# One decoder layer: tokens carry residual, weight and number into their expert slots, and the experts finish and scatter the rows

**Profile.** One profiled execution on the slowest core, in us unless ns is written; L12 is line 12 of the kernel. 1 busy time (PEld: TensorE's weight loads), 2 busy tenths in 40 slices (PEclk: granted clock), 3 DMA queues, 4 the chain that ended last, 5 costly groups with the idle time before them and its releaser, 6 DMA issues. The chain is left out here.

```text
span 2745.9 us, 65663 instructions
## 1 busy us (share of the span) xinstructions
PE 2553.2 (93%) x17680; PEld 2018.1 (73%) x17680; DVE 1703.4 (62%) x6410; ACT 1692.0 (62%) x4624; POOL 1430.1 (52%) x1429
## 2 busy tenths in 40 slices
PE   7979999999999999999999999999999999869920
PEld 6867777777777777777777777777777777659920
DVE  3336666666666666666666666666666666535556
ACT  3336666666666666666666666666666666546623
POOL 1135555555555566655555555566555555400057
PEclk9989999999999999999999999999999999979965
DMA  7531111111111111111111111111111110043156
GB/s 260 206 108 41 45 44 44 44 40 43 43 42 43 42 43 43 42 41 39 41 41 41 41 41 41 40 41 41 41 41 40 40 38 28 14 165 138 62 156 219
DMA packets 132896, 178.37 MB, mean 65 GB/s; under 512 B 56117, under 2 KB 79040, under 8 KB 130670
## 3 DMA queue, kind: packets, MB, share of 16 engines
q1 hardware_dynamic: 119790, 155.30, 17.8%
q0 software_dynamic: 6144, 12.37, 1.5%
q10 hardware_dynamic: 6912, 10.10, 1.0%
HBM read 128.38 MB, written 53.74 MB: 66 GB/s over the span
## 5 line engine op out<-in xcount | busy, mean ns | idle before, releaser
L1241 POOL TENSOR_SCALAR prob<-prob,inv_total 128x333 f32<-128x333 f32 x512 | 593.6, 1159 | 773.0 <-DVE inv_total L1011 773.0
L1005 DVE CUSTOM_DVE_ANT_0 masked<-score,mask_add 128x333 f32<-128x333 f32 x1024 | 475.7, 502 | 579.0 <-PE score L708 564.7
L895 ACT ACTIVATE prob<-masked,low 128x333 f32<-128x333 f32 x1024 | 576.0, 565 | 257.2 <-DVE low L1005 257.2
L902 ACT ACTIVATE prob_t<-prt 128x384 f32<-128x384 f32 x1024 | 475.9, 494 | 277.1 <-PE prt L731 275.2
L731 PE MATMUL prt<-consts,prob 128*128 128x128 f32 x3072 | 466.3, 274 | 2.2 <-POOL prob L1241 1.8
L744 PE MATMUL score<-prob_t,v_s 128*64 128x256 f32 (+1 forms) x3072 | 388.6, 387 | 1.0 <-ACT prob_t L902 0.7
L731 PEld LDWEIGHTS prt<-consts,prob 128*128 128x128 f32 x3072 | 355.0, 141 | 25.6 <-issue 3.1
L708 PE MATMUL score<-k_s,q_s 64*128 64x333 f32 x2048 | 361.3, 469 | 0.0
L1215 POOL TENSOR_SCALAR mask_add<-mask_in 128x1024 bf16<-128x1024 uint8 x256 | 272.6, 1065 | 21.6
L744 PEld LDWEIGHTS score<-prob_t,v_s 128*64 128x64 f32 (+1 forms) x3072 | 198.1, 136 | 109.8 <-issue 0.9
L1016 DVE TENSOR_SCALAR prob<-prob,inv_total 128x333 f32<-128x333 f32 x512 | 237.5, 464 | 18.1
(11 more groups left out here) (197 smaller groups left out, 5817.7 us busy)
## 6 DMA issues: line engine op xcount, KB each, us to landing
mask_in<-in_mask SPq DMA_DIRECT2D x128, 256.0 KB, 2.7
v_s<-gv_dram SPq DMA_DIRECT2D x64, 154.0 KB
k_s<-gk_dram SPq DMA_DIRECT2D x256, 38.5 KB, 1.7
gk_dram<-gk_out ACTq DMA_DIRECT2D x40, 231.0 KB, 3.9
gv_dram<-gv_out SPq DMA_DIRECT2D x16, 512.0 KB, 3.2
x_t_in<-in_x_t SPq DMA_DIRECT2D x32, 256.0 KB, 2.6
f_t_in<-in_f_t SPq DMA_DIRECT2D x32, 256.0 KB, 3.9
x_in<-in_x SPq DMA_DIRECT2D x32, 256.0 KB, 3.7
```

Source lines behind the costliest of these rows:

```text
L895: act.activation(prob[:, m, 0:NK], masked[:, m, :], ACT.Exp, bias=low[:, c:c + 1], scale=-1.0, accum_out=total[:, c:c + 1]).then_inc(prob_ ...
L902: act.activation(prob_t[:, i, :, t * P:t * P + P], prt[m % 2][:, 0:PW].rearrange("p (k q) -> p k q", k=3), ACT.Copy).then_inc(prob_t_ready, 1)
L1005: dve.tensor_tensor_reduce(masked[:, m, :], score[m][:, 0:NK], mask_add[:, c % (4 * RING), :], -SCALE, 3e38, ALU.add, ALU.min, low[:, c:c ...
L1241: pool.tensor_scalar(prob[:, m, 0:NK], prob[:, m, 0:NK], inv_total[:, c:c + 1], None, ALU.mult).then_inc(pool_weighted, 1)
```

**Old kernel.**

| what | value |
|---|---|
| median of 3 runs (lowest, highest) | 2749.13 us (2744.77, 2749.61) |
| profiled execution: time, span | 2747.69 us, 2745.9 us |
| busy share PE, DVE, ACT, POOL | 93%, 62%, 62%, 52% |
| slots zeroed: 16 writes of 256 KB | issued from 147.5 us |
| indirect gather of 128 rows, to landing | 3.4 us median |
| indirect scatter of 128 tokens, to landing | 2.5 us median |
| POOL TENSOR_SCALAR 128x333, mean | 1159 ns |
| stretch 1000 to 2000 us: POOL waits before that instruction | 336.4 us for 230 |
| loads of one expert: slots 512 KB, wi 1024 KB, wo 1024 KB, to landing | 3.9, 5.9, 8.2 us median |

**Computes.**

```python
x = _layernorm(x + linear_attention(x))
x = _layernorm(x + cross_attention(x, ...))
# _L0_ffn_ref
residual = tokens                                   # 8192 x 256
tokens = _layer_norm(tokens, ln_gamma, ln_beta)
logits = tokens @ gate_weight.T
probs = softmax(logits); top1 = argmax(logits)
rank = ...                                          # place among the tokens of the same expert
keep = rank < CAPACITY                              # 512
weight = probs[top1] * keep
slot = where(keep, rank, 0)
dispatch = zeros((E, CAPACITY, H)).at[top1, slot].add(tokens * keep[:, None])
h = gelu(einsum('ech,ehi->eci', dispatch, wi))
expert_out = einsum('eci,eih->ech', h, wo)
combined = weight[:, None] * expert_out[top1, slot]
out = residual + combined
x = _layernorm(out)
```

**Modification.** A slot row is now 514 floats: token, x2, half the weight, and the token's number. The slots are filled ahead with zeros and a number beyond the last token. A dropped token's result, x2 normalised, is computed by GpSimd (`bases`) in step 4 of each period and stored for all tokens to the output, where x2 was stored to DRAM before; experts overwrite the rows of kept tokens. The experts multiply, add, normalise and scatter finished rows; their next load waits for the output products of the expert two before. `combine` is removed. `all_experts` and `following` are as before.

```diff
-ROUTER_CHAIN = 17
+ROW = 2 * C + 2
+BEYOND = 1e5
+ROUTER_CHAIN = 16
-        x2_dram = dram("x2_dram", [B, P, TT, C])
-        slots_dram = dram("slots_dram", [E * CAP, C])
-        rows_dram = dram("rows_dram", [E * CAP, C])
+        slots_dram = dram("slots_dram", [E * CAP, ROW])
...
-        experts(nc, io, consts, slots_dram, rows_dram)
-        combine(nc, io, weight, gather_at, half_pow, x2_dram, rows_dram)
+        experts(nc, io, consts, half_pow, slots_dram)
...
             def store(b):
-                sp.wait_ge(x2_ready, b + 1)
+                sp.wait_ge(base_ready, b + 1)
                 stand(sp, sp_stood)
-                sp.dma_start(batch_of(x2_dram, b), x2[:, :, :]).then_inc(x2_stored, 16)
+                sp.dma_start(batch_of(io["out"], b), base[:, :, :]).then_inc(base_stored, 16)
...
             for n in range(ZEROED):
-                sp.dma_start(slot_rows[n], tok[:, :, :].rearrange("p t c -> p (t c)")).then_inc(slots_zeroed, 16)
+                sp.dma_start(slot_rows[n], flat(row)).then_inc(slots_zeroed, 16)
...
             def attended(r, link):
 
-                dve.wait_ge(x2_free, r + 1)
+                dve.wait_ge(rows_free, r + 1)
+                dve.wait_ge(slots_zeroed, 16 * ZEROED)
+                wait(dve, scattered, 32 * r)
                 dve.wait_ge(rstd_ready, r + 1)
                 normalise(x2, z2, mv, rstd, x2_ready)
                 dve.wait_ge(x2_ready, r + 1)
-                moments(x2, r_stats, r_mv, r_var, link, r_var_ready)
+                moments(x2, r_stats, r_mv, None, link, None)
+                dve.tensor_scalar(r_var[:, 0, :], r_mv[:, :, 1], EPS_LN, None, ALU.add)
+                dve.tensor_scalar(r_var[:, 1, :], r_mv[:, :, 1], EPS_LN / 4, None, ALU.add).then_inc(r_var_ready, 1)
...
+                dve.tensor_scalar(row_weight, p_top[:, :], 0.5, None, ALU.mult)
+                link(dve.tensor_copy(row_token, token[:, :]))
+                link(dve.tensor_scalar(token[:, :], token[:, :], float(S), None, ALU.add))
...
-                link(dve.scalar_tensor_tensor(out=kept_rank[:, :], in0=rank[:, :], scalar=float(CAP), in1=rank[:, :],
-                                              op0=ALU.is_lt, op1=ALU.mult))
...
-                link(dve.tensor_copy(gather_at[:, bass.ds(r * TT, TT)], slot_f[:, :]))
-                link(dve.scalar_tensor_tensor(out=weight[:, bass.ds(r * TT, TT)], in0=rank[:, :], scalar=float(CAP),
-                                              in1=p_top[:, :], op0=ALU.is_lt, op1=ALU.mult))
...
+            def bases(r):
+
+                pool.wait_ge(rows_free, r + 1)
+                pool.wait_ge(x2_ready, r + 1)
+                pool.wait_ge(r_rstd_ready, r + 1)
+                stand(pool, pool_stood)
+                for t in range(TT):
+                    last = pool.tensor_scalar(base[:, t, :], x2[:, t, :], r_mv[:, t, 0:1], r_rstd[:, 1, t:t + 1],
+                                              ALU.subtract, ALU.mult)
+                last.then_inc(base_ready, 1)
...
                     pool.indirect_dma_start(
                         out=slots_dram, out_offset=bass.IndirectOffsetOnAxis(ap=scatter_at[:, t:t + 1], axis=0),
-                        in_=tok[:, t, :], in_offset=None, bounds_check=last_slot, oob_is_err=False
+                        in_=row[:, t, :], in_offset=None, bounds_check=last_slot, oob_is_err=False
                     ).then_inc(scattered, 16)
...
+                    if j == 4 and route:
+                        bases(p - 1)
...
-        slots_in = [sb(f"slots_in{i}", [P, ST, C]) for i in range(2)]
+        slots_in = [sb(f"slots_in{i}", [P, ST, ROW]) for i in range(2)]
...
             def load(g, i):
                 e = 2 * g + i
-                wait(sp, t_full, KC * (e - 2) + KC)
+                wait(sp, o_ready, 2 * (e - 1))
                 wait(sp, weight_split, PIECES * (e - 2) + PIECES)
...
+            def outputs(g, i, v):
+
+                e = 2 * g + i
+                dve.wait_ge(o_full, 2 * e + v + 1)
+                for u in range(2):
+                    t = 2 * v + u
+                    last = dve.scalar_tensor_tensor(out=y[i][:, t, :], in0=ps_o[v][:, u * C:u * C + C],
+                                                    scalar=slots_in[i][:, t, 2 * C:2 * C + 1],
+                                                    in1=slots_in[i][:, t, C:2 * C], op0=ALU.mult, op1=ALU.add)
+                last.then_inc(o_ready, 1)
+                dve.wait_ge(o_ready, 2 * e + v + 1)
+                for u in range(2):
+                    last = dve.bn_stats(st[:, u, :], y[i][:, 2 * v + u, :])
+                last.then_inc(y_chain, 1)
+                dve.wait_ge(y_chain, 2 * (2 * e + v) + 1)
+                stand(dve, v_stood)
+                for u in range(2):
+                    last = dve.bn_aggr(m[:, v, u, :], st[:, u, :])
+                last.then_inc(y_chain, 1)
+                dve.wait_ge(y_chain, 2 * (2 * e + v) + 2)
+                dve.tensor_scalar(var[:, v, :], m[:, v, :, 1], EPS_LN / 4, None, ALU.add).then_inc(var_done, 1)
+
+            def norm(g, i, v):
+                dve.wait_ge(root_done, 2 * (2 * g + i) + v + 1)
+                for u in range(2):
+                    t = 2 * v + u
+                    last = dve.tensor_scalar(y[i][:, t, :], y[i][:, t, :], m[:, v, u, 0:1], root[:, v, u:u + 1],
+                                             ALU.subtract, ALU.mult)
+                last.then_inc(y_ready, 1)
+
             def expert(g, i, last):
                 e = 2 * g + i
+                tokens(g, i)
                 for f in range(IT):
                     dve.wait_ge(hidden_rounded, IT * e + f + 1)
                     dve.tensor_tensor(hidden[1][:, f, :], gelu[:, f % 2, :], plain(hidden[0][:, f, :]),
                                       ALU.subtract).then_inc(hidden_split, 1)
+                    if f == 0 and not (is_zero(g) and i == 0):
+                        norm(g - 1 + i, 1 - i, 1)
                 if not last:
                     slots(*following(g, i))
                     for n in range(PIECES):
                         weight(*following(g, i), n)
-                for v in range(ST // 2):
-                    dve.wait_ge(o_full, 2 * e + v + 1)
-                    wait(dve, rows_stored, 16 * e)
-                    dve.tensor_copy(rows[:, 2 * v:2 * v + 2, :],
-                                    ps_o[v][:, :].rearrange("p (t c) -> p t c", t=2)).then_inc(o_ready, 1)
+                outputs(g, i, 0)
+                norm(g, i, 0)
+                outputs(g, i, 1)
+                if last:
+                    norm(g, i, 1)
...
-def combine(nc, io, weight, gather_at, half_pow, x2_dram, rows_dram):
...
+            def scatter(g, i, v):
+                pool.wait_ge(y_ready, 2 * (2 * g + i) + v + 1)
+                stand(pool, g_stood)
+                for t in (2 * v, 2 * v + 1):
                     pool.indirect_dma_start(
+                        out=out_rows, out_offset=bass.IndirectOffsetOnAxis(ap=token[i][:, t:t + 1], axis=0),
+                        in_=y[i][:, t, :], in_offset=None, bounds_check=last_token, oob_is_err=False
+                    ).then_inc(out_stored[i], 16)
+
+            def expert(g, i, last):
+                e = 2 * g + i
+                pool.wait_ge(token_ready, e + 1)
+                for v in range(2):
+                    pool.wait_ge(var_done, 2 * e + v + 1)
+                    pool.tensor_tensor(root[:, v, :], var[:, v, :], half_pow[:, 0:2], ALU.pow).then_inc(root_done, 1)
+                    scatter(g, i, v)
```

More of the change, by code:

```diff
@@ L43 @@
 IT = I // P
-TILES = B * TT
+ROW = 2 * C + 2
+BEYOND = 1e5
 EPS_LIN = 1e-6
@@ L115, in dram @@
             return nc.dram_tensor(name, shape, F32, kind="Internal").ap()
-        x2_dram = dram("x2_dram", [B, P, TT, C])
-        slots_dram = dram("slots_dram", [E * CAP, C])
-        rows_dram = dram("rows_dram", [E * CAP, C])
[L122 to L125, removed]
+        slots_dram = dram("slots_dram", [E * CAP, ROW])
         gk_dram = dram("gk_dram", [PAIRS, P, B * G])
         gv_dram = dram("gv_dram", [B * G, XF])
+        consts = keep.enter_context(nc.sbuf_tensor("consts", [P, 3 * P + NL + E], F32))
+        half_pow = keep.enter_context(nc.sbuf_tensor("half_pow", [P, 2 * TT], F32))
         with ExitStack() as w:
@@ L144, in decoder_kernel @@
             prepare(nc, io, consts, weights, gk_dram, gv_dram)
-            attention_and_router(nc, io, consts, weights, weight, gather_at, half_pow, x2_dram, slots_dram, gk_dram,
-                                 gv_dram)
-        experts(nc, io, consts, slots_dram, rows_dram)
-        combine(nc, io, weight, gather_at, half_pow, x2_dram, rows_dram)
+            attention_and_router(nc, io, consts, weights, half_pow, slots_dram, gk_dram, gv_dram)
+        experts(nc, io, consts, half_pow, slots_dram)
 def prepare(nc, io, consts, weights, gk_dram, gv_dram):
@@ L382, in _, with attention_and_router @@
```

(220 more changed lines are left out.)

**Forecast.** TensorE was taken to bound the attention periods and experts, with no matmul in the last stage. Saving 110 us there and giving 23 back, net 87, led to 2662 us, 8 in 10 between 2642 and 2688.

**Outcome.** The edit saved 3.9% of the run time.

| | median us (lowest, highest) | span of the profiled execution |
|---|---|---|
| before | 2747.13 (2744.77, 2749.61) | 2745.9 us |
| after | 2639.52 (2637.56, 2641.07) | 2637.9 us |

The ratio is 0.9608, 95% interval 0.9596 to 0.9620: the kernel is 107.6 us faster. The median before is of four executions here, and of three (2749.13 us) in the table further up.

A forecast was written before the change was run, and what follows sets the result against it.

The forecast's parts named there:

- Main cause: Last stage, behind the last matmul: all 122 us are on the path and the change removes them.
- The swap at the end: Behind the last matmul: 122 us go, a tail of some 12 us comes in their place, saving 110 us.
- 5 us from the last scatter's issue to the end: End of the new tail: about 3 us to landing and 2 to close.
- The costs given back: Start, experts and attention periods: added costs together take 23 us back from the saving, net 87.
- The fill of the slots: Start: 4.2 MB more at 241 GB/s are 17 us, ahead of first-period masks and keys; 12 us counted.
- The periods: 32 attention periods: GpSimd gains two passes of roughly 0.9 us in 69; 5 us in all.
- The experts: Between two experts: a burst of VectorE work delays the first hidden splits; 4 us over eight.
- The first expert's load: Before the experts: the first load has 0.5 MB more ahead of the weights; 2 us.
- The way it could have become slower: Periods: new GpSimd passes and earlier scatter wait delay weighings over 3 us in each of 32; about 2765 us; slower 0.02.

**Why the forecast was right on the mechanism and too high on the time.**

**Main cause (right).** The forecast put the gain in the last stage, and that is where it came from. This stage, which gathered each token's expert row, added the residual, normalised and stored, ran with no matmul beside it. Without it, and with nothing else changed, the kernel took 2629.54 us against 2747.13: that stage is 117.6 us. The kernel after takes 2639.52, so it keeps 107.6 of them. A stretch of the last stage in the kernel before (bounds, length, busy PE, PEld, DVE, ACT, POOL with counts, granted clock, DMA share, GB/s):

```profile
2680.00:2746.00 66.00, 0.00 (x0) 0.00 (x0) 43.02 (x179) 22.69 (x42) 49.37 (x52) 0.50 0.68 218
```

TensorE does nothing. No other engine is full either, GpSimd at 49 of 66 us being the fullest, nor are the queues: the stage is a loop of dependent steps. The chain of work that ended last goes from the issue of a gather to its landing and to the multiply-add, and from there over the statistics to the next gather:

```profile
2656.18 1.17 POOL got L1635
...
2659.66 4.27 DMA got<-rows_dram,at
2664.12 0.89 DVE y L1681 x2
```

**Why the finishing work is free now.** Most of the saving is overlap and not leaner work. When each expert was made to wait until the rows of the one before were finished and stored, the kernel took 2739.64 us, 100.1 more than the change and only 7.5 less than before. TensorE waited 86.0 us between the experts, seven times, and behind each wait the first 7 to 14 matmuls started every 0.43 us instead of every 0.22 to 0.24, which lost 14 us in all; the granted clock behind the first wait was 0.51 for 4.6 us. The finishing itself did get shorter: 86.0 us of waits and the 11.8 us tail are 97.8 us in the open, against 122.2 before. The slow matmuls are the pattern that the Trainium skill describes in "TensorE: Matmul & The Clock Gate", section "HAM oscillation — how this bites in real kernels": a wait between groups of matmuls is paid a second time in slow matmuls behind it. The trace agrees (a 512-wide matmul every 0.43 us behind the wait, every 0.22 later).

**The swap at the end (right).** The forecast took 122 us away and put a tail of some 12 in its place, whose terms add up to 11.2. Measured are 122.2 and 11.8. Its 5 us from the last scatter's issue to the end measured 4.6 (2633.28, where the issue ends, to 2637.9).

**The costs given back (wrong).** The forecast added 23 us for what the fill, the first expert's load, the experts and the periods would cost, and they came to 2.4 between the two profiles. This step puts the forecast 21 us too high. Another 2 us of its error is its starting point, the median of 2749.13 us, which is 2747.13 with a fourth execution. Term by term:

- *The fill of the slots, forecast at 12 us, measured within -0.5 to 4.7 us.* With the larger fill alone, in the kernel before, the ratio was 1.0008 (0.9998 to 1.0017). This is the term that was mis-sized most, in two ways. The rate of 241 GB/s was a mean over 20 us in which the queue was partly idle. In 40 slices of 1 us from 145 to 185 us of the kernel before, the fill moves about 400 GB/s, so that 4.2 MB take 10.5 us and not 17:

```profile
DMA  0269999999999999989200000000986000000002
GB/s 0 90 197 257 325 406 399 412 391 395 391 381 404 385 393 301 275 226 318 92 0 0 0 0 0 0 0 2 266 266 221 31 0 0 0 0 0 0 0 56
```

And the delayed loads had slack, time between the making of a tile and its first use: before, GpSimd made the first mask tile from 171.6 us on and VectorE first used it at 182.9. After the change GpSimd waits for the mask, and still has both its tiles made at 179.3, ahead of the first use at 180.5:

```profile
177.13 2.19 POOL L1234 TENSOR_SCALAR mask_add<-mask_in 128x1024 bf16<-128x1024 uint8 x2 [6.33 <-DMA mask_in<-in_mask]
```

TensorE's idle time there comes from the dependent chain of the first linear attention and not from the delayed loads. In the kernel before it waits for a tile that GpSimd splits only after a power, and for that power's input GpSimd waits 16.7 us (the waits of 110 to 290 us: in total, times, longest):

```profile
POOL l_rstd L1206 <- DVE l_var L989: 18.1, 2, 16.7
...
PE score L642 <- POOL f_t_lo L1221: 4.9, 1, 4.9
```

The slack is nearly used up by now: when the changed kernel was given another 8.4 MB of fill, it took 2661.94 us, 22.4 more, and TensorE waited 21.8 us for grid keys. Their load is issued after the fill, on the same queue. The Trainium skill, "DMA: Bandwidth & Descriptors", section "Queues, rings and completion order", says that on each DMA engine the descriptors of a queue's ring are consumed in ring order; the trace agrees with that. There the keys' load landed 16.0 us after its issue at 185.7 us; in the kernel before the longest of these loads took 4.1 us.

- *The periods, forecast at 5 us, measured 3.1.* The two profiles give 2206.6 and 2209.7 us from the first to the last masked score. This pair hides a spread: three profiles of kernels with the periods of before gave 2206.2 to 2206.6, and three with the periods of after 2207.0, 2209.7 and 2209.7. So the cost lies between about 0.4 and 3.5 us, at most 0.1 us a period. A pass of GpSimd over a dropped token's row (`bases`) takes 1.22 us and not 0.9. In the stretch of 1000 to 2000 us GpSimd's waits ahead of its weighings (probabilities times 1/total) fell from 336.4 to 294.8 us, 41.6 less, while the new passes took 34.2: the work went into waits. Before, then after:

```profile
L1241 POOL TENSOR_SCALAR prob<-prob,inv_total 128x333 f32<-128x333 f32 x230 | 267.3, 1162 | 336.4 <-DVE inv_total L1011 336.4
```

```profile
L1260 POOL TENSOR_SCALAR prob<-prob,inv_total 128x333 f32<-128x333 f32 x230 | 269.2, 1170 | 294.8 <-DVE inv_total L1007 292.8
...
L1223 POOL TENSOR_SCALAR base<-row,r_mv,r_rstd 128x256 f32<-128x256 f32 x28 | 34.2, 1222 | 1.4
```

Which of the changes inside a period causes this was not separated.

- *The experts, forecast at 4 us, measured 0.0.* From the first transpose to the last matmul it is 194.0 us in both kernels. VectorE is busy 75 of 100 us there instead of 56, and TensorE stays full, so the work that VectorE gains between two experts does not reach it.
- *The first expert's load, forecast at 2 us, measured 1.5.* From issue to the first transpose it is 5.4 instead of 3.9 us.
- *The first period starts 2.4 us earlier, which was not forecast.* The first masked score was at 182.9 us before and at 180.5 after. The change's larger fill did not delay it in any profile: with the small fill it was at 182.9 and, without the last stage, at 184.1; with the larger one at 180.5, at 181.6 where the experts wait for each other, and at 180.4 in the kernel before with the larger fill alone. The granted clock from 160 to 180 us was 0.68 and 0.66 in the first two, and 0.74, 0.74 and 0.83 in the other three. With so few profiles, and up to 1.2 us between executions with the same fill, it is not shown that the fill brings the start forward; what raised the clock is open.

**The way it could have become slower (did not occur).** Named were weighings delayed by over 3 us in each of the 32 periods, for a time of about 2765 us, which is 3.2 us a period above the forecast. A period grew by at most 0.1 us.

**What to carry to other kernels.**

Work behind the last matmul counts in full, and the same work attached to a loop that TensorE fills can cost little but its last round: here a stage of 117.6 us became 10.0, of which 7.7 are the longer tail behind the last matmul. Before a delay is charged to the path, look for when the delayed tile is made and when it is first used; if the gap is larger than the delay, charge nothing, and otherwise only what is left over. Here 4.2 MB more fitted into a gap of 11 us, and the next 8.4 MB cost 22.4. Take a queue's rate from slices in which it is busy, never from a mean that holds its idle time.

**What was unexpected in the hardware.**

A subtraction and multiplication in one instruction on GpSimd takes 1.22 us for 128x256 values in SBUF, while its single multiplication of 128x333 values takes 1.17, so per value the two operations cost more than one. On VectorE the same operation on 128x256 takes 0.41 us. In the tail of the kernel after, GpSimd is idle for 1.60 us between its power and the scatter that follows. VectorE's normalisation takes 0.73 us of that and ends at 2630.14; the scatter's issue starts at 2630.97. So about 0.8 us are pure hand-over, which compares with 1.04 us for the issue itself.
